# Third cross-attention of a twelve-block network: exponentials in four SBUF buffers, scaled by ScalarE, with the score banks returned earlier

## Chip, cores and metric

The kernel runs on one core of a Trainium2 chip. The metric is the device time of one launch in microseconds (us), the median of several executions.

## What is computed

The program is a network of four layers with three blocks each (cross-attention, attention, feed-forward) on x of 128 sequences x 32 rows x 128, with a context of 128 x 257 x 128. All in f32. The change lies in the cross-attention of the third layer (L2), with 16 heads of 64:

```python
def _L2_xattn_ref(x, context, mask, Wq, Wk, Wv, Wo, bo):
    ...
    q = (x @ Wq).reshape(b, n, h, d)
    k = (context @ Wk).reshape(b, m, h, d)
    v = (context @ Wv).reshape(b, m, h, d)
    sim = jnp.einsum('bihd,bjhd->bhij', q, k) * scale
    ...
    sim = jnp.where(mask[:, None, None, :], sim, neg)
    attn = jax.nn.softmax(sim, axis=-1)
    out = jnp.einsum('bhij,bjhd->bihd', attn, v)
    out = out.reshape(b, n, h * d)
    return out @ Wo + bo
```

## The kernel before

The blocks run one after the other, each with its own programs for TensorE, VectorE, ScalarE and the DMA queue. The engines' queues are in order, and the order is written out by hand; semaphores tie them together. GpSimd works at something else: it runs a recurrence over the 257 context rows (`Memory.scan_group`, L2763 to L2775, seven operations per row) that only the last cross-attention needs. It pauses twice; its second part begins shortly before the stage of this change and ends near its last tiles, its third part begins when the block after this stage has ended.

The stage (`L2Xattn`) works in 32 tiles of 128 rows, which are 4 sequences of 32 rows. Wq and Wk are multiplied into one matrix beforehand, Wv and Wo into another. Each sequence is two halves of 8 heads: half u = 0 to 7 of a tile, sequence u // 2. The scores of a half are 256 rows (8 heads x 32) x 257 keys, so two PSUM banks: banks 0 and 1 for even halves, 2 and 3 for odd ones. In step u of a tile

- TensorE does `scores` of half u + 2 (L3566 adds the mask bias, L3569 the products), in even steps the transposes of a context (L3552), the `transposes` of the probabilities of half u (L3580, bank 4), in even steps `heads` of the sequence before (L3588, bank 7), in step 1 the transpose of the next normalized rows (L3525), in steps 2 to 5 a quarter of the next tile's queries (L3534, bank 5), in step 3 the `output` of the tile before (L3606, L3607), and in step 7 `last_probs` (L3596);
- ScalarE does `exps` of half u + 1 (L3687: two activations with the row sums accumulated), in even steps the copy of the context transposes (L3681), `probs` of half u (L3695, bank 4 to SBUF), in step 1 the copy L3677, in steps 2 to 5 the query copy (L3673);
- VectorE does, in odd steps, the copy of the heads (L3779), in step 4 the residual add (L3784), then `negmax` of half u + 2 (L3749), in even steps a column copy (L3745), then `normalize` of half u + 1 (L3753 the reciprocals, L3758 two scalings from PSUM to the SBUF tile e), in even steps `spread_last` (L3765: the last key's probabilities, spread over columns by a product with a constant, both in SBUF), in step 0 the normalization of the next rows (L3742), and in step 7 `spread_rows` (L3774).

Half numbers above 7 are those of the next tile. The exponentials are written over the scores in their bank. `scores` of half u + 2 waits for the signal `p_r` of half u (its bank has been read by VectorE's scaling), `transposes` for the same signal. `late(i, k, per, n)` says whether a wait has anything to wait for yet.

Of the kernel before, what the change touches and what calls it, by code (L numbers as in the profile page):

```python
# [19 lines left out]
ALU = mybir.AluOpType  # L20
ACT = mybir.ActivationFunctionType
# [3 lines left out]
T = 257  # L25
# [2788 lines left out]
def late(i, k, per, n):  # L2814

    return not isinstance(i, int) or i * per + k >= n
# [550 lines left out]
class L2Xattn(Block):  # L3367
# [8 lines left out]
    def plan(self):  # L3376
# [6 lines left out]
        self.WVO = self.sb("wvo", [P, 16 * P])  # L3383
        self.e = self.sb("e", [P, 2, 2, T])
        self.pt = self.sb("pt", [P, 2, self.KT, 2, 2 * P])
# [116 lines left out]
    def tensor(self, e):  # L3502
# [52 lines left out]
        def scores(i, u, p):  # L3555
            b, half = u // 2, u % 2
            if late(i, u, 8, 2):
                e.wait_ge(self.p_r.sem, self.p_r.at(i, u - 1))
            if half == 0:
# [13 lines left out]
        def transposes(i, u):  # L3573
            e.wait_ge(self.p_r.sem, self.p_r.at(i, u + 1))
            if late(i, u, 8, 1):
                e.wait_ge(self.pt_r.sem, self.pt_r.at(i, u))
            for k in range(self.KT):
                for cc in range(2):
                    a = (2 * k + cc) * P
                    ins = e.transpose(PB[4][:, a:a + P], self.e[:, u % 2, cc, k * P:(k + 1) * P], ident)  # L3580
            ins.then_inc(self.pt_ps.sem, 1)
# [69 lines left out]
    def scalar(self, e):  # L3651
# [31 lines left out]
        def exps(i, u):  # L3683
            e.wait_ge(self.nm_r.sem, self.nm_r.at(i, u + 1))
            for cc in range(2):
                s = PB[2 * (u % 2) + cc][:, 0:T]
                ins = e.activation(s, s, ACT.Exp, bias=self.nm[:, u, cc:cc + 1], accum_out=self.rs[:, u, cc:cc + 1])  # L3687
            ins.then_inc(self.e_r.sem, 1)

        def probs(i, u):  # L3690
# [6 lines left out]
        def tile(i, p, turn, first, last):  # L3697
            for u in range(8):
                ahead = self.half(i, u, 1, last)
                seq = self.seq(i, u // 2, last)  # L3700
                if ahead:
                    exps(*ahead)
                if u % 2 == 0 and seq:
                    copy_context_T(*seq)
                probs(i, u)
                if u == 1 and not last:
                    copy_xnT(i + 1)
                if u in (2, 3, 4, 5) and not last:
                    queries(i + 1, u - 2, 1 - p)
# [10 lines left out]
    def vector(self, e):  # L3720
# [29 lines left out]

        def normalize(i, u):
            e.wait_ge(self.e_r.sem, self.e_r.at(i, u + 1))
            e.reciprocal(self.rs[:, u, :], self.rs[:, u, :]).then_inc(self.rs_r.sem, 1)  # L3753
            e.wait_ge(self.rs_r.sem, self.rs_r.at(i, u + 1))
            if late(i, u, 8, 2):
                e.wait_ge(self.pt_ps.sem, self.pt_ps.at(i, u - 1))
            for cc in range(2):
                ins = e.tensor_scalar(self.e[:, u % 2, cc, :], PB[2 * (u % 2) + cc][:, 0:T], self.rs[:, u, cc:cc + 1], None, ALU.mult)  # L3758
            ins.then_inc(self.p_r.sem, 1)

        def spread_last(i, b):
            e.wait_ge(self.p_r.sem, self.p_r.at(i, 2 * b + 2))
            if b == 0 and late(i, 0, 1, 1):
                e.wait_ge(self.el_ps.sem, self.el_ps.at(i - 1))
            e.tensor_tensor(self.lx[:, 16 * b:16 * b + 16].rearrange("p (c h) -> p c h", h=4),  # L3765
                            self.e[:, :, :, T - 1:T].rearrange("p a c o -> p (a c) o").to_broadcast([P, 4, 4]),
                            n.const("headrow").rearrange("p (o h) -> p o h", o=1).to_broadcast([P, 4, 4]), ALU.mult).then_inc(self.lx_r.sem, 1)
# [20 lines left out]
        def tile(i, p, turn, first, last):  # L3788
            for u in range(8):
# [14 lines left out]
                if ahead:  # L3804
                    normalize(*ahead)
                if u % 2 == 0:
# [11 lines left out]
        for u in range(2):  # L3818
            negmax(0, u)
        normalize(0, 0)  # L3820
        self.tiles(e, tile)
# [347 lines left out]
```

## Time and profile before

| | us |
|---|---|
| median of 3 executions | 4404.01 (4399.98 to 4408.77) |
| profiled execution | 4412.88 |
| its span, first to last instruction | 4411.2 |
| TensorE busy | 3684.4 |
| VectorE busy | 2838.6 |
| GpSimd busy | 2493.7 |
| ScalarE busy | 2276.2 |
| mean granted TensorE clock | 0.941 |

Busy time is the time in which an engine executes something, and matmuls overlap in their pipeline, so it does not say how much an engine could still take. The stage of the change is about a quarter of the span.

### The profile page before, as it was taken

The numbers are of one execution on the slowest core, as the hardware profiler recorded it, in microseconds if no ns is written. First come the engines' busy times: TensorE is split into PE (matmuls) and PEld (weight loads), VectorE is DVE, ScalarE is ACT, GpSimd is POOL, SyncE is SP. The second block draws the span as 40 slices with busy tenths as digits, with TensorE's granted clock in tenths as the row PEclk, the third lists the DMA queues.
The fourth block names the chain that finished last, engine by engine and source line by source line (L and its number), as shares of the span: only waits on it lengthen the run. The fifth ranks groups of instructions, "written<-read, shape, count | busy, mean of one in ns | idle before, by whom it ended". The sixth has DMA issues, their size and how long they took to land.

```text
span 4411.2 us, 82089 instructions
## 1 busy us (share of the span) xinstructions
PE 3684.4 (84%) x25218; PEld 2728.4 (62%) x25218; DVE 2838.6 (64%) x6443; ACT 2276.2 (52%) x5715; POOL 2493.7 (57%) x1869
## 2 busy tenths in 40 slices
PE   6777799999786687887888888888679994877998
PEld 3444466666576577885767667666457773654665
DVE  5666566666776786855666666665965663765655
ACT  6777466666465465634544444444534442443232
POOL 5999999999900000009999999990089997000000
PEclk9999799999899899988999999999889996988999
DMA  5555221122100000011111111111000000000000
GB/s 179 179 181 178 67 65 60 51 65 60 41 7 3 5 14 10 1 44 42 37 37 34 40 31 37 39 32 49 0 17 15 21 21 8 29 0 1 1 0 19
DMA packets 120992, 189.95 MB, mean 43 GB/s; under 512 B 10448, under 2 KB 89168, under 8 KB 119968
## 3 DMA queue, kind: packets, MB, share of 16 engines
q1 hardware_dynamic: 111584, 137.84, 9.5%
q0 software_dynamic: 9280, 50.53, 3.6%
q8 instruction: 65, 1.06, 0.1%
q14 instruction: 63, 0.52, 0.0%
HBM read 133.48 MB, written 54.85 MB: 43 GB/s over the span
## 4 chain that ended last, share of the span: by engine, by line
PE 55%; DVE 16%; POOL 11%; issue 8%; ACT 8%; DVEq 1%; DMA 0%; POOLq 0%; SPq 0%; ACTq 0%
PE banks L3569 5%; PE banks L3588 4%; PE banks L3534 3%; POOL memory L2775 3%; POOL memory_t L2763 3%; PE banks L3606 3%; PE banks L1664 3%; PE banks L1402 2%; PE banks L1665 2%; POOL memory_t L2773 2%; PE banks L3052 2%; PE banks L3039 2%; PE banks L3580 2%; PE banks L3016 2%; PE banks L3566 2%
## 5 line engine op out<-in xcount | busy, mean ns | idle before, releaser
L2763 POOL TENSOR_TENSOR memory_t<-memory,memory_scan 128x1024 f32<-128x1024 f32 x257 | 607.8, 2365 | 1012.4 <-DVE stats L383 995.4
L2775 POOL TENSOR_TENSOR memory<-memory,memory_t 128x1024 f32<-128x1024 f32 x257 | 606.8, 2361 | 20.2
L2773 POOL TENSOR_TENSOR memory_t<-memory_mk,memory_scan 128x1024 f32<-128x1024 f32 x257 | 506.9, 1972 | 20.2
L1402 PEld LDWEIGHTS banks<-w,L_ffn_hidden 128*128 128x128 f32 x2816 | 343.6, 193 | 81.6 <-issue 80.5
L1402 PE MATMUL banks<-w,L_ffn_hidden 128*128 128x128 f32 x2816 | 345.9, 276 | 0.0
L2765 POOL TENSOR_TENSOR memory_t<-memory_t 128x512 f32<-128x512 f32 x257 | 330.6, 1286 | 20.1
L3749 DVE TENSOR_REDUCE L_xattn_negmax<-banks 128x2 f32<-128x514 f32 x256 | 177.1, 692 | 243.6 <-PE banks L3569 242.7
L1391 DVE SCALAR_TENSOR_TENSOR L_ffn_acc<-banks,L_ffn_expertweights,L_ffn_acc 128x128 f32<-128x128 f32 x672 | 189.0, 343 | 201.6 <-PE banks L1402 200.0
L3176 ACT ACTIVATE L_xattn_e<-banks,L_xattn_negmax 128x257 f32<-128x257 f32 x512 | 238.6, 473 | 112.2 <-DVE L_xattn_negmax L3271 108.5
L3569 PE MATMUL banks<-L_xattn_cT,w 128*128 128x257 f32 x1024 | 272.0, 389 | 0.0
L1496 ACT ACTIVATE L_ffn_hidden<-banks,w 128x512 f32<-128x512 f32 x224 | 153.2, 687 | 213.2 <-PE banks L1529 206.3
L3271 DVE TENSOR_REDUCE L_xattn_negmax<-banks 128x2 f32<-128x514 f32 x256 | 176.1, 688 | 127.2 <-PE banks L3039 120.9
L3588 PE MATMUL banks<-L_xattn_pt,L_xattn_cx 128*128 128x512 f32 x512 | 246.6, 605 | 0.5 <-ACT L_xattn_pt L3695 0.5
L3687 ACT ACTIVATE banks<-banks,L_xattn_negmax 128x257 f32<-128x257 f32 x512 | 232.1, 454 | 9.2 <-DVE L_xattn_negmax L3749 8.8
L3758 DVE TENSOR_SCALAR L_xattn_e<-banks,L_xattn_rowsum 128x257 f32<-128x257 f32 x512 | 224.8, 481 | 15.9
L3695 ACT COPY L_xattn_pt<-banks 128x512 f32<-128x512 f32 x256 | 150.1, 586 | 135.5 <-PE banks L3580 119.1
L1529 PE MATMUL banks<-L_ffn_xnT,w 128*128 128x512 f32 x448 | 214.5, 602 | 0.0
L3566 PE MATMUL banks<-L_xattn_mb,L_xattn_onesb 128*128 128x257 bf16 x512 | 100.4, 278 | 126.1 <-DVE L_xattn_e L3758 100.9
L1637 ACT ACTIVATE L_ffn_silu<-banks 128x512 f32<-128x512 f32 x128 | 75.7, 597 | 234.3 <-PE banks L1665 234.2
L3569 PEld LDWEIGHTS banks<-L_xattn_cT,w 128*128 128x128 f32 x1024 | 179.2, 195 | 18.1
L2767 POOL TENSOR_TENSOR memory_t<-memory_t 128x256 f32<-128x256 f32 x257 | 159.6, 621 | 20.2
L3681 ACT COPY L_xattn_cT<-banks 128x256 f32<-128x256 f32 x128 | 47.7, 373 | 237.5 <-PE banks L3552 237.5
(554 smaller groups left out, 9661.3 us busy)
## 6 DMA issues: line engine op xcount, KB each, us to landing
scan_inputs<-memory_og SPq DMA_DIRECT2D x64, 768.0 KB, 3.6
memory_scan<-scan_inputs POOLq DMA_DIRECT2D x64, 768.0 KB, 4.6
L_xattn_cx<-in_context SPq DMA_DIRECT2D x256, 128.0 KB, 2.2
memory_rows<-in_context SPq DMA_DIRECT2D x65, 256.0 KB, 3.8
L_xattn_mb<-mask_bias SPq DMA_DIRECT2D x32, 257.0 KB
w<-in_w_L_xattn SPq DMA_DIRECT2D x1, 4160.0 KB, 13.0
w<-in_w_L_ffn SPq DMA_DIRECT2D x1, 3669.0 KB, 11.6
w<-in_w_L_ffn SPq DMA_DIRECT2D x1, 3076.0 KB, 10.4
```

The source lines that it names most:

```text
L1391: ins = e.scalar_tensor_tensor(out=self.acc[:, j, :], in0=y, scalar=self.cw[p][:, j, x:x + 1], in1=self.acc[:, j, :], op0=ALU.mult, op1=AL ...
L1402: ins = e.matmul(self.net.PB[4 + x % 2][:, j * P:(j + 1) * P], self.h[:, (2 * x + k) % 4, j * P:(j + 1) * P], w[:, a:a + P], start=(k == 0 ...
L1529: e.matmul(PB[n % 4][:, :], w["w1"][:, n * P:(n + 1) * P], self.xnTs[p][:, :], start=True, stop=True)\
L2763: e.tensor_tensor(self.t1[:], self.M[:], ka, ALU.mult).then_inc(c.sem, 1)
L2765: e.tensor_tensor(self.t2[:], self.t1[:, :, :, 0:4], self.t1[:, :, :, 4:8], ALU.add).then_inc(c.sem, 1)
L2773: e.tensor_tensor(self.t1[:], self.mk[:].rearrange("p i (h o) -> p i h o", o=1).to_broadcast(full), ku, ALU.mult).then_inc(c.sem, 1)
L2775: ins = e.tensor_tensor(self.M[:], self.M[:], self.t1[:], ALU.add)
L3176: ins = e.activation(self.e[:, u % 4, cc, :], PB[2 * (u % 2) + cc][:, 0:T], ACT.Exp, bias=self.nm[:, u, cc:cc + 1], accum_out=self.rs[p][: ...
L3569: ins = e.matmul(PB[c][:, 0:T], self.qx[p][:, b, 4 * c:4 * c + 4, :].rearrange("p h s -> p (h s)"), self.cT[b % 2][:, :], start=False, sto ...
L3588: ins = e.matmul(PB[7][:, :], self.cx[p][b][:, k, :], self.pt[:, b % 2, k].rearrange("p c h -> p (c h)"), start=(k == 0), stop=(k == 1))
L3687: ins = e.activation(s, s, ACT.Exp, bias=self.nm[:, u, cc:cc + 1], accum_out=self.rs[:, u, cc:cc + 1])
L3758: ins = e.tensor_scalar(self.e[:, u % 2, cc, :], PB[2 * (u % 2) + cc][:, 0:T], self.rs[:, u, cc:cc + 1], None, ALU.mult)
```

## The change

In `L2Xattn` the SBUF tile e gets four places for halves instead of two. ScalarE's `exps` writes the exponentials there (place u % 4) and no longer over the scores. Ahead of them it waits, if there is anything to wait for, for the transposes of half u - 4 and for `spread_last` of the sequence that had the place. `scores` of half u + 2 waits for the exponentials of half u (`e_r`) instead of `p_r`. VectorE keeps the reciprocals only (`reciprocals`); the two scalings become a function `normalize` of ScalarE, at the beginning of its step u, for half u, in place in e. `transposes` and `spread_last` read place u % 4 and still wait for `p_r`, which ScalarE now gives. The indices of `spread_last` follow.

```diff
--- before.py
+++ after.py
@@ -3381,7 +3381,7 @@
         self.oT = [wbuf[:, (2 + k) * 2048:(3 + k) * 2048].rearrange("p (h t) -> p h t", h=16) for k in range(2)]
         self.A = self.sb("wqk", [P, 16 * P])
         self.WVO = self.sb("wvo", [P, 16 * P])
-        self.e = self.sb("e", [P, 2, 2, T])
+        self.e = self.sb("e", [P, 4, 2, T])
         self.pt = self.sb("pt", [P, 2, self.KT, 2, 2 * P])
         self.cx = [[self.sb(f"cx{k}{b}", [P, self.KT, D]) for b in range(SEQS)] for k in range(2)]
         self.cT = [self.sb(f"cT{k}", [P, T]) for k in range(2)]
@@ -3555,7 +3555,7 @@
         def scores(i, u, p):
             b, half = u // 2, u % 2
             if late(i, u, 8, 2):
-                e.wait_ge(self.p_r.sem, self.p_r.at(i, u - 1))
+                e.wait_ge(self.e_r.sem, self.e_r.at(i, u - 1))
             if half == 0:
                 e.wait_ge(self.cT_r.sem, self.cT_r.at(i, b + 1))
                 e.wait_ge(self.kl_r.sem, self.kl_r.at(i, b + 1))
@@ -3577,7 +3577,7 @@
             for k in range(self.KT):
                 for cc in range(2):
                     a = (2 * k + cc) * P
-                    ins = e.transpose(PB[4][:, a:a + P], self.e[:, u % 2, cc, k * P:(k + 1) * P], ident)
+                    ins = e.transpose(PB[4][:, a:a + P], self.e[:, u % 4, cc, k * P:(k + 1) * P], ident)
             ins.then_inc(self.pt_ps.sem, 1)
 
         def heads(i, b, p):
@@ -3682,10 +3682,21 @@
 
         def exps(i, u):
             e.wait_ge(self.nm_r.sem, self.nm_r.at(i, u + 1))
+            if late(i, u, 8, 4):
+                e.wait_ge(self.pt_ps.sem, self.pt_ps.at(i, u - 3))
+            if late(i, u // 2, 4, 2):
+                e.wait_ge(self.lx_r.sem, self.lx_r.at(i, u // 2 - 1))
             for cc in range(2):
                 s = PB[2 * (u % 2) + cc][:, 0:T]
-                ins = e.activation(s, s, ACT.Exp, bias=self.nm[:, u, cc:cc + 1], accum_out=self.rs[:, u, cc:cc + 1])
+                ins = e.activation(self.e[:, u % 4, cc, :], s, ACT.Exp, bias=self.nm[:, u, cc:cc + 1], accum_out=self.rs[:, u, cc:cc + 1])
             ins.then_inc(self.e_r.sem, 1)
+
+        def normalize(i, u):
+            e.wait_ge(self.rs_r.sem, self.rs_r.at(i, u + 1))
+            for cc in range(2):
+                s = self.e[:, u % 4, cc, :]
+                ins = e.activation(s, s, ACT.Copy, scale=self.rs[:, u, cc:cc + 1])
+            ins.then_inc(self.p_r.sem, 1)
 
         def probs(i, u):
             b, half = u // 2, u % 2
@@ -3698,6 +3709,7 @@
             for u in range(8):
                 ahead = self.half(i, u, 1, last)
                 seq = self.seq(i, u // 2, last)
+                normalize(i, u)
                 if ahead:
                     exps(*ahead)
                 if u % 2 == 0 and seq:
@@ -3748,22 +3760,16 @@
             e.wait_ge(self.s_ps.sem, self.s_ps.at(i, u + 1))
             e.tensor_reduce(self.nm[:, u, :], n.PS[:, 2 * (u % 2):2 * (u % 2) + 2, 0:T], AX.X, ALU.max, negate=True).then_inc(self.nm_r.sem, 1)
 
-        def normalize(i, u):
+        def reciprocals(i, u):
             e.wait_ge(self.e_r.sem, self.e_r.at(i, u + 1))
             e.reciprocal(self.rs[:, u, :], self.rs[:, u, :]).then_inc(self.rs_r.sem, 1)
-            e.wait_ge(self.rs_r.sem, self.rs_r.at(i, u + 1))
-            if late(i, u, 8, 2):
-                e.wait_ge(self.pt_ps.sem, self.pt_ps.at(i, u - 1))
-            for cc in range(2):
-                ins = e.tensor_scalar(self.e[:, u % 2, cc, :], PB[2 * (u % 2) + cc][:, 0:T], self.rs[:, u, cc:cc + 1], None, ALU.mult)
-            ins.then_inc(self.p_r.sem, 1)
 
         def spread_last(i, b):
             e.wait_ge(self.p_r.sem, self.p_r.at(i, 2 * b + 2))
             if b == 0 and late(i, 0, 1, 1):
                 e.wait_ge(self.el_ps.sem, self.el_ps.at(i - 1))
             e.tensor_tensor(self.lx[:, 16 * b:16 * b + 16].rearrange("p (c h) -> p c h", h=4),
-                            self.e[:, :, :, T - 1:T].rearrange("p a c o -> p (a c) o").to_broadcast([P, 4, 4]),
+                            self.e[:, 2 * (b % 2):2 * (b % 2) + 2, :, T - 1:T].rearrange("p a c o -> p (a c) o").to_broadcast([P, 4, 4]),
                             n.const("headrow").rearrange("p (o h) -> p o h", o=1).to_broadcast([P, 4, 4]), ALU.mult).then_inc(self.lx_r.sem, 1)
 
         def spread_rows(i):
@@ -3802,7 +3808,7 @@
                     last_key(*seq)
                 ahead = self.half(i, u, 1, last)
                 if ahead:
-                    normalize(*ahead)
+                    reciprocals(*ahead)
                 if u % 2 == 0:
                     spread_last(i, b)
                 if u == 0 and not last:
@@ -3817,7 +3823,7 @@
             last_key(0, b)
         for u in range(2):
             negmax(0, u)
-        normalize(0, 0)
+        reciprocals(0, 0)
         self.tiles(e, tile)
         copy_heads(TILES - 1, 3, 1)
         add_tile(TILES - 1)
```

## Rows read from the trace of the kernel before

**Rows 1.** The page, part 1: busy us (share of the span) and instructions.

```profile
PE 3684.4 (84%) x25218; PEld 2728.4 (62%) x25218; DVE 2838.6 (64%) x6443; ACT 2276.2 (52%) x5715; POOL 2493.7 (57%) x1869
```

**Rows 2.** Table by stretches: engines' busy us (instructions), granted clock, DMA.

```profile
2120.00:2990.00 870.00, 761.33 (x4579) 598.50 (x4580) 556.15 (x1264) 426.72 (x1293) 798.85 (x600) 0.98 0.12 36
...
2989.33:3020.87 31.54, 28.08 (x175) 22.17 (x173) 17.90 (x48) 16.10 (x49) 0.00 (x0) 1.00 0.06 18
```

**Rows 3.** Timeline of VectorE: the residual adds of tiles 1, 28, 29.

```profile
2100.53 0.29 DVE L3784 TENSOR_TENSOR x<-banks,x 128x128 f32 x1 [3.56 <-PE banks L3607]
...
2989.64 0.29 DVE L3784 TENSOR_TENSOR x<-banks,x 128x128 f32 x1 [3.56 <-PE banks L3607]
...
3021.18 0.29 DVE L3784 TENSOR_TENSOR x<-banks,x 128x128 f32 x1 [3.56 <-PE banks L3607]
```

**Rows 4.** Groups of 2120 to 2990 us: busy us, mean ns | idle before.

```profile
L2763 POOL TENSOR_TENSOR memory_t<-memory,memory_scan 128x1024 f32<-128x1024 f32 x82 | 193.9, 2365 | 5.3
...
L3687 ACT ACTIVATE banks<-banks,L_xattn_negmax 128x257 f32<-128x257 f32 x422 | 191.3, 454 | 7.0 <-DVE L_xattn_negmax L3749 6.7
...
L3758 DVE TENSOR_SCALAR L_xattn_e<-banks,L_xattn_rowsum 128x257 f32<-128x257 f32 x422 | 185.3, 481 | 13.5
...
L2773 POOL TENSOR_TENSOR memory_t<-memory_mk,memory_scan 128x1024 f32<-128x1024 f32 x83 | 163.4, 1969 | 6.5
...
L3765 DVE TENSOR_TENSOR L_xattn_lx<-L_xattn_e,consts 128x16 f32<-128x16 f32 x105 | 110.3, 1050 | 4.8
...
L2765 POOL TENSOR_TENSOR memory_t<-memory_t 128x512 f32<-128x512 f32 x82 | 104.7, 1276 | 6.4
```

**Rows 5.** L3765 over the whole stage: duration ns min/median/max, first and last start.

```profile
L3765 DVE TENSOR_TENSOR L_xattn_lx<-L_xattn_e,consts x128: 176/967/2820, 2022.2 to 3058.1; 128x16 f32<-128x16 f32 x128
```

**Rows 6.** Waits of 2120 to 2990 us: total, times, longest.

```profile
PE banks L3566 <- DVE L_xattn_e L3758: 82.3, 53, 2.0
```

**Rows 7.** Timeline of TensorE, tile without GpSimd: start us, us, engine, line, operation.

```profile
2997.06 0.39 PE L3566 MATMUL banks<-L_xattn_mb,L_xattn_onesb 128*128 128x257 bf16 x2 [0.80 <-ACT w L3673]
...
3002.06 0.31 PE L3596 MATMUL banks<-consts,L_xattn_lx 128*128 128x32 f32 x2
...
3003.72 0.39 PE L3566 MATMUL banks<-L_xattn_mb,L_xattn_onesb 128*128 128x257 bf16 x2 [1.36 <-DVE L_xattn_e L3758]
...
3004.82 0.38 PE L3552 MATMUL banks<-consts,L_xattn_cx 128*128 128x128 f32 x2
...
3005.04 0.60 PE L3580 MATMUL banks<-consts,L_xattn_e 128*128 128x128 f32 x4
...
3005.48 1.88 PE L3588 MATMUL banks<-L_xattn_pt,L_xattn_cx 128*128 128x512 f32 x4
...
3007.20 0.39 PE L3566 MATMUL banks<-L_xattn_mb,L_xattn_onesb 128*128 128x257 bf16 x2
...
3010.30 0.39 PE L3566 MATMUL banks<-L_xattn_mb,L_xattn_onesb 128*128 128x257 bf16 x2 [1.30 <-DVE L_xattn_e L3758]
```

**Rows 8.** Scalings with a column and exponentials into SBUF, on ScalarE elsewhere.

```profile
3822.92 1.70 ACT L2361 ACTIVATE L_attn_qm<-L_attn_rotated,consts 128x256 f32<-128x256 f32 x4 [5.92 <-DVE L_attn_rotated L2277]
...
L2361 ACT ACTIVATE L_attn_qm<-L_attn_rotated,consts 128x256 f32<-128x256 f32 x64 | 27.1, 496 | 5.9 <-DVE L_attn_rotated L2277 5.9
...
L3176 ACT ACTIVATE L_xattn_e<-banks,L_xattn_negmax 128x257 f32<-128x257 f32 x512 | 238.6, 473 | 112.2 <-DVE L_xattn_negmax L3271 108.5
```

**Rows 9.** Timeline of VectorE, same tile: maximum, then reciprocal.

```profile
3001.82 0.69 DVE L3749 TENSOR_REDUCE L_xattn_negmax<-banks 128x2 f32<-128x514 f32 x1 [0.40 <-PE banks L3569]
...
3002.43 0.15 DVE L3753 RECIPROCAL L_xattn_rowsum<-L_xattn_rowsum 128x2 f32<-128x2 f32 x1
```

**Rows 10.** Table by stretches, behind a long spread.

```profile
2944.00:2946.00 2.00, 2.00 (x8) 1.49 (x7) 1.93 (x6) 0.96 (x2) 1.92 (x2) 0.50 0.00 0
```

**Rows 11.** Waits of 3190 to 3760 us.

```profile
POOL memory_t L2763 <- DVE stats L383: 234.9, 1, 234.9
...
PEld banks L3882 <- POOL memory L2775: 44.1, 1, 44.1
```


## Prediction

> **What bounds the kernel now.** The engine table comes first [rows 1]: TensorE is busy 84% of the span, no other engine over two thirds. That average says nothing of the stage that is changed, so the next view is the table by stretches [rows 2]. From 2120 to 2990 us, inside the third cross-attention and with GpSimd's scan beside it, TensorE is busy 761 of 870 us, VectorE 556, ScalarE 427. The stage runs from about 2014 to 3067 us.
>
> The landmark for a tile is the residual add, once per tile [rows 3]. From tile 1 to tile 28 there are 27 tiles in 889.1 us, 32.93 us each, all with GpSimd at work. From tile 28 to 29, with GpSimd idle, it is 31.54 us. The scan beside the stage thus costs 1.39 us per tile.
>
> The waits of the stage say where TensorE idles [rows 6]: the scores (L3566) wait for the scaled exponentials of VectorE, 82 us in 53 waits; some wait for ScalarE's query copy [rows 7]. The timeline of the tile without GpSimd gives them in place [rows 7]. I read start-to-start times there: scores 1.09 us, context transposes 0.22, probability transposes 0.44, heads 1.72 (L3566 at 3003.72, L3552 at 3004.82, L3580 at 3005.04, L3588 at 3005.48, the next scores at 3007.20), queries 0.88, last probabilities 0.22, xn transpose 0.11, output 3.80. With 8, 4, 8, 4, 4, 1, 1 and 1 of them a tile is 27.65 us; the three gaps then have to make the other 3.89 us, and they do: 0.97 ahead of the next tile's half 0 (query copy), 1.44 ahead of half 2 and 1.47 ahead of half 4 (both: the bank waits for VectorE's scaling).
>
> **What the change removes.** Those two gaps, 2.91 us: scores now wait for the exponentials of the half that had the bank, which ended over 1 us before TensorE asks. VectorE loses two scalings per half, 2 x 0.48 us [rows 4]. That alone is worth nothing: in the tile without GpSimd it is busy 17.9 of 31.5 us [rows 2].
>
> **What it adds.** ScalarE gets 16 scalings per tile. This operation does not stand in the stage, but an ACTIVATE with Copy and a scale column, SBUF to SBUF, 256 columns, does in a later one [rows 8]: 496 ns each, four in 1.70 us, so a start every (1.70 - 0.50) / 3 = 0.40 us. A pair holds ScalarE 0.80 us and is done after 0.90 us. Lower bound: the plain copy of 256 columns, 0.37 us each, with a start about every 0.27, 0.54 held and 0.64 to the end. Upper bound: without overlap, 0.99. I take 0.80 and 0.90, since function, memories and scale are the same. Eight pairs add 6.4 us to ScalarE's 16.1 per tile: room, so what counts is the order. The exponentials now land in SBUF; the first cross-attention does that with 473 ns instead of 454 [rows 4, 8], 0.04 us per pair. The four buffers of SBUF and the two new waits of the exponentials (a transposition and a spread, both several steps back) cost nothing: they are done a step or more earlier. No DMA is added or moved, and no bank.
>
> The Trainium skill (ScalarE: Activation LUTs, Rules for kernel authors) says that multiplications belong on VectorE and not on ScalarE. Here the row of VectorE is 481 ns from PSUM and that of ScalarE 496, so the duration alone (16 x 15 ns) would make 0.2 us per tile; by the page the move is a loss, by the rows it turns on the place in the queue.
>
> **The new order, walked through.** I count from the start of the scores of half 7 (step 5). Handovers: start of the maximum to start of the reciprocal 0.61 [rows 9], from there to the scaling 0.25 (VectorE's own scaling follows by 0.19 to 0.29), ScalarE's end to TensorE's start 0.17 and start of the exponentials to reciprocal 1.22 (both read in the tile of [rows 7]).
>
> (a) Step 5: ScalarE first copies queries (from 0.20, holds 0.48), then scales half 5 until 1.58; the transposes start at 1.75 where the scores leave TensorE at 1.09: gap 0.66. (b) Half 0 of the next tile still waits for the query copy: 3.07 to 4.03, gap 0.96, as before. (c) Step 0: the scores of the next half 1 start at 7.50 and are out at 8.76; maximum at 8.79, reciprocal at 9.40, ScalarE is free of the copy of step 7 at 9.71, half 0 is scaled at 10.61, its transposes start at 10.78 where TensorE is ready at 10.56: gap 0.22. (d) Step 2: the spread of sequence 0 (L3765) can start at 13.40 only, as it now waits for ScalarE's scaling of half 1, and the normalization, head copy, maximum and reciprocal stand behind it: the last three start at 13.95, 14.57 and 15.18, half 2 is scaled at 16.33, transposes 16.52 instead of 15.89: gap 0.63. (e) Step 3: scaling behind the query copy, as (a): 0.66. Sum 3.13 us in place of 3.89; with the 0.04 us per pair where they lie on the chain, 3.25. So a tile without GpSimd goes from 31.54 to 30.9, a gain of 0.65 us, not 2.9: the wait moves from scores to transposes.
>
> **With GpSimd.** The spread L3765 takes 0.18 us alone, and 1.05 on average beside the scan, up to 2.82 [rows 4, 5]: 0.87 us more, and in time it ends where an operation of GpSimd ends. Before, the spread of sequence 3 has 0.8 us of slack (in the tile without GpSimd the head copy and the maximum behind it wait 0.42 and 0.40 for TensorE) and that of sequence 0 has 0.40 [rows 9]. The GpSimd operations of a scan step of 10.3 us are 2.36, 2.36, 1.97 and 1.28 us and three shorter ones [rows 4]; a spread that comes at a random moment waits for the rest of one, and beyond a slack of s that is on average the sum of (d - s)^2 / 20.6 over them: 0.31 us for 0.8 and 0.53 for 0.4, 0.85 per tile (and 0.85 for no slack, near the measured 0.87). The rest of the 1.39 are stretches at a granted clock of 0.50 [rows 10], the lower level, 1.2 GHz, a few us after a long gap: nine of about 3.3 us in the stage.
>
> After the change all spreads start later against the queue. Spread 2 starts at 1.77; maximum, reciprocal, scaling of half 6 follow, and from 0.20 us on each delay moves the scaling of half 7 and so spread 3. Spread 3 has 0.43 of slack in all; spread 0 none, by (d). Cost: 0.87 + (0.87 + 0.87 - 0.63) = 1.98 us per tile against 0.85, so 1.1 more. The queue behind the waiting spread is the head copy, the maximum, the reciprocal, and ScalarE waits for the last.
>
> **The sum.** Tiles with the scan, some 29.5: +1.13 - 0.65 = +0.48 us each, +14. Tiles without, 2.5: -1.6. Together +12 us, and nothing else on the way moves: after its second part GpSimd waits 235 us for the end of the stage after this one [rows 11], so it sets no end there; its third part starts at that end, and the last cross-attention waits 44 us for it [rows 11], so a shift passes on whole. The profiled execution is 4412.9 us (span 4411.2), 0.2% over the median of 4404.0; the difference is carried to the median: 4416 us.
>
> **Rivals.** (1) Faster: the spreads fall into the gaps between GpSimd's operations no worse than before. Nothing in the profile fixes their phase, since a scan step of 10.3 us and a tile of 31 to 33 pull at each other. Then the gain is 0.65 x 32 = 21 us (4383). If the gaps, no longer 1.4 us and more but five short ones, also spare the nine low stretches, about half of 9 x 3.3 = 15 us more (4368). If the scaling has the lower price, (a), (c), (d) and (e) shrink by 0.25 each, 1 us per tile: also on this side. (2) Even: gain and added stall cancel, 4404; the two terms, 0.65 and 1.13, are each unsure by 0.5. (3) Lock-in: a spread ends with a GpSimd operation, and the next one, some 5.4 us later, falls at the start of a long one, as after L2775 or L2763. Then it is 1.9 us and not 1.05 twice per tile: 1.7 us more in the worst mix, 1.3 over the stage, 4416 + 38 = 4454. (4) Table loads between Exp and Copy would cost 1.28 us each, hundreds of us; the stage already copies between exponentials and shows one load in all, so I leave this at 1%, within (3). That the banks' wait does go, I do not doubt; that it was all of the gain is what the walk denies. The point from which rival (1) decides: an added stall under 0.65 us per tile.
>
> **How the numbers follow.** Forecast (own range 4408 to 4435) 0.40, rival (1) 0.31, (2) 0.24, (3) 0.05. A measurement of this kernel tells 0.2%, 9 us, from no change. Slower: 0.40 + 0.05; same 0.24; faster 0.31. The range from 4376 to 4450 takes in rival (1) but for its end with all bounds together, and most of rival (3).
>
> **What would show it.** In the profile after: no wait of L3566 for VectorE; instead waits of the transposes (L3580) for ScalarE's scaling, about 0.2 to 0.7 us, four per tile, longer beside the scan; the tile without GpSimd at 30.9 us; ScalarE's scalings at 0.50 us; the spread's start about 0.2 us after ScalarE's scaling with VectorE idle ahead of it. I am wrong if tiles beside the scan are at 32.3 us or less, if the transposes don't wait, or if the low stretches are gone.

## The result: faster, and where it came from

Against the kernel before, the changed kernel takes 4364.4 us in the median of four executions (4353.7 to 4375.8) where the one before takes 4404.6: a ratio of 0.9908, 95% interval 0.9884 to 0.9931. Measured once more beside other kernels (a_again, six executions) it took 4355.2 us against 4407.7, ratio 0.9879 (0.9853 to 0.9905). So it is 0.9 to 1.2% faster, 40 to 53 us, where I had forecast 12 us slower and a range down to 4376. The profiled execution has a span of 4351.9 us, 59 us under that of before.

Below are the engine table of the changed kernel's page (before: [rows 1]) and its table by stretches for the stage beside the scan (before: [rows 2]).

```profile
PE 3689.1 (85%) x25218; PEld 2711.3 (62%) x25218; DVE 2602.5 (60%) x5931; ACT 2459.5 (57%) x6227; POOL 2493.0 (57%) x1869
```

```profile
2120.00:2980.00 860.00, 796.55 (x4787) 607.66 (x4787) 366.79 (x885) 604.05 (x1794) 798.40 (x601) 1.00 0.12 37
```

Over the whole kernel VectorE gave 236 us away and ScalarE took 183. TensorE is now busy 93% of this stretch instead of 88%, and the clock column reads 1.00 where it read 0.98. The stage is where the time went: from its first residual add to its last it took 2068.5 to 3067.1 before and 2061.7 to 3009.0 now, 998.7 and 947.3 us. Of the 59 us of span, 51 lie between these two landmarks, 7 ahead of the first and 1 behind the last.

Timeline of VectorE in the changed kernel, residual adds of tiles 1, 13 to 17 and 28 (before: [rows 3]):

```profile
2093.11 0.29 DVE L3790 TENSOR_TENSOR x<-banks,x 128x128 f32 x1 [3.14 <-PE banks L3607]
...
2466.66 0.29 DVE L3790 TENSOR_TENSOR x<-banks,x 128x128 f32 x1 [3.18 <-PE banks L3607]
...
2497.38 0.29 DVE L3790 TENSOR_TENSOR x<-banks,x 128x128 f32 x1 [3.79 <-PE banks L3607]
...
2528.25 0.29 DVE L3790 TENSOR_TENSOR x<-banks,x 128x128 f32 x1 [3.19 <-PE banks L3607]
...
2559.71 0.29 DVE L3790 TENSOR_TENSOR x<-banks,x 128x128 f32 x1 [3.17 <-PE banks L3607]
...
2591.08 0.29 DVE L3790 TENSOR_TENSOR x<-banks,x 128x128 f32 x1 [3.17 <-PE banks L3607]
...
2933.14 0.29 DVE L3790 TENSOR_TENSOR x<-banks,x 128x128 f32 x1 [3.17 <-PE banks L3607]
```

27 tiles in 840.0 us are 31.11 us each, against 32.93. The single tiles are 30.7, 30.9, 31.5 and 31.4 us, over and over (the five rows in the middle show four of them).

Waits of the changed kernel, 2120 to 2980 us (before: [rows 6]):

```profile
DVE L_xattn_lx L3771 <- ACT L_xattn_e L3698: 285.4, 110, 3.9
...
PE banks L3580 <- ACT L_xattn_e L3698: 38.6, 96, 0.5
...
ACT L_xattn_e L3698 <- DVE L_xattn_rowsum L3765: 15.5, 47, 0.7
...
PE banks L3566 <- ACT w L3673: 21.1, 28, 0.8
```

Scores wait for no scaling any more. The transposes (L3580) wait for ScalarE's scaling (L3698) instead, 96 times, but 0.5 us at the most, where the scores waited up to 2.0. VectorE's spread (L3771, L3765 before) waits 285 us for the same scaling, and that costs little, as will be seen.

Groups of the changed kernel in the same stretch (before: [rows 4]), and the spread over the whole stage with its shortest, middle and longest duration (before: [rows 5]):

```profile
L3691 ACT ACTIVATE L_xattn_e<-banks,L_xattn_negmax 128x257 f32<-128x257 f32 x442 | 203.6, 468 | 0.0
L3698 ACT ACTIVATE L_xattn_e<-L_xattn_e,L_xattn_rowsum 128x257 f32<-128x257 f32 x442 | 201.8, 508 | 16.3 <-DVE L_xattn_rowsum L3765 15.5
...
L3771 DVE TENSOR_TENSOR L_xattn_lx<-L_xattn_e,consts 128x16 f32<-128x16 f32 x110 | 92.8, 844 | 285.4 <-ACT L_xattn_e L3698 285.4
```

```profile
L3771 DVE TENSOR_TENSOR L_xattn_lx<-L_xattn_e,consts x128: 176/764/1572, 2019.6 to 3000.8; 128x16 f32<-128x16 f32 x128
```

The scaling takes 508 ns (the prediction took 496), exponentials into SBUF 468 (it took 473). The spread takes 844 ns on average instead of 1050, and never more than 1.57 us instead of 2.82 (in a_again's profile up to 2.32).

### The profile page after: what moved, and what is told of

Same layout as the page of the kernel before. It is cut to its first block, busy times and chain, and to the rows that moved or that the text cites. A ratio compares the mean times of both kernels' runs of the same rounds, so it can differ in the third digit from the quotient of the medians.

```text
span 4351.9 us, 82567 instructions
## 1 busy us (share of the span) xinstructions
PE 3689.1 (85%) x25218; PEld 2711.3 (62%) x25218; DVE 2602.5 (60%) x5931; ACT 2459.5 (57%) x6227; POOL 2493.0 (57%) x1869
## 4 chain that ended last, share of the span: by engine, by line
PE 54%; DVE 15%; POOL 11%; ACT 10%; issue 8%; DVEq 1%; ACTq 0%; DMA 0%; POOLq 0%; SPq 0%
PE banks L3588 4%; PE banks L3580 3%; POOL memory L2775 3%; POOL memory_t L2763 3%; PE banks L3606 3%; PE banks L3534 3%; PE banks L1664 2%; PE banks L3569 2%; ACT L_xattn_e L3698 2%; PE banks L1402 2%; PE banks L1665 2%; POOL memory_t L2773 2%; PE banks L3052 2%; PE banks L3039 2%; PE banks L3016 2%
## 5 line engine op out<-in xcount | busy, mean ns | idle before, releaser
L3176 ACT ACTIVATE L_xattn_e<-banks,L_xattn_negmax 128x257 f32<-128x257 f32 x512 | 238.6, 473 | 111.7 <-DVE L_xattn_negmax L3271 108.0
L3771 DVE TENSOR_TENSOR L_xattn_lx<-L_xattn_e,consts 128x16 f32<-128x16 f32 x128 | 103.7, 810 | 326.4 <-ACT L_xattn_e L3698 326.4
L3698 ACT ACTIVATE L_xattn_e<-L_xattn_e,L_xattn_rowsum 128x257 f32<-128x257 f32 x512 | 233.8, 508 | 18.1 <-DVE L_xattn_rowsum L3765 17.2
L3691 ACT ACTIVATE L_xattn_e<-banks,L_xattn_negmax 128x257 f32<-128x257 f32 x512 | 235.9, 469 | 1.1 <-DVE L_xattn_negmax L3761 1.1
L3580 PE MATMUL banks<-consts,L_xattn_e 128*128 128x128 f32 x1024 | 160.3, 279 | 46.3 <-ACT L_xattn_e L3698 45.4
L3580 PEld LDWEIGHTS banks<-consts,L_xattn_e 128*128 128x128 f32 x1024 | 115.6, 141 | 93.7 <-issue 81.2
```

Of the source, the lines that this page charges most:

```text
L3176: ins = e.activation(self.e[:, u % 4, cc, :], PB[2 * (u % 2) + cc][:, 0:T], ACT.Exp, bias=self.nm[:, u, cc:cc + 1], accum_out=self.rs[p][: ...
L3580: ins = e.transpose(PB[4][:, a:a + P], self.e[:, u % 4, cc, k * P:(k + 1) * P], ident)
L3691: ins = e.activation(self.e[:, u % 4, cc, :], s, ACT.Exp, bias=self.nm[:, u, cc:cc + 1], accum_out=self.rs[:, u, cc:cc + 1])
L3698: ins = e.activation(s, s, ACT.Copy, scale=self.rs[:, u, cc:cc + 1])
```

## The experiments

In the names a is the changed kernel and b the one before. All times of tiles are from the profiles, of which each kernel has one; means are over the 27 tiles between the adds of tiles 1 and 28; "stage" is from its first residual add to its last, 998.7 us before and 947.3 after.

**The scan kept out of the stage (b_alone, a_alone).** GpSimd's second part starts only behind the block after this one.

```diff
-    PAUSES = [(28, "L1_ffn"), (54, "L2_attn")]
+    PAUSES = [(28, "L2_attn")]
```

> The kernel before with GpSimd's scan kept out of the whole stage (its second part begins only after the next block), so the total is some 500 to 900 us longer and only the tile counts. Both theories: every tile 31.5 us as the one tile without GpSimd, no stretch at the lower clock. If tiles still come out near 32.9, the 1.39 us per tile are not from the scan at all.

> The changed kernel with the scan kept out of the stage in the same way. The theory of the walk (the part of the prediction without GpSimd is right, the part with it wrong): tile 30.8 to 30.9 us, so 0.65 less than the kernel before under the same condition, 21 us over the stage. Rival, that the walk itself missed a gain: 30.2 us or less, so that most of the 1.8 us per tile seen beside the scan are there without it too.

Residual adds of tiles 2 and 29, first of b_alone, then of a_alone:

```profile
2130.34 0.29 DVE L3784 TENSOR_TENSOR x<-banks,x 128x128 f32 x1 [3.56 <-PE banks L3607]
...
2984.66 0.29 DVE L3784 TENSOR_TENSOR x<-banks,x 128x128 f32 x1 [3.55 <-PE banks L3607]
```

```profile
2122.18 0.29 DVE L3790 TENSOR_TENSOR x<-banks,x 128x128 f32 x1 [4.13 <-PE banks L3607]
...
2951.16 0.29 DVE L3790 TENSOR_TENSOR x<-banks,x 128x128 f32 x1 [4.12 <-PE banks L3607]
```

854.3 and 829.0 us for 27 tiles: 31.64 and 30.70 us. The change is worth 0.94 us per tile without the scan, 30.6 us in the times (5361.7 and 5331.1, one execution each). And the scan costs the kernel before 1.29 us per tile and the changed one 0.41. Neither of the two has a stretch at the lower clock in the stage. TensorE's timeline of a_alone shows the walk's gaps in place; the walk counts from the scores of half 7, here 2893.80:

```profile
2893.80 0.39 PE L3566 MATMUL banks<-L_xattn_mb,L_xattn_onesb 128*128 128x257 bf16 x2
...
2895.51 0.65 PE L3580 MATMUL banks<-consts,L_xattn_e 128*128 128x128 f32 x4 [0.47 <-ACT L_xattn_e L3698]
...
2897.81 0.39 PE L3566 MATMUL banks<-L_xattn_mb,L_xattn_onesb 128*128 128x257 bf16 x2 [0.75 <-ACT w L3673]
...
2904.53 0.65 PE L3580 MATMUL banks<-consts,L_xattn_e 128*128 128x128 f32 x4
...
2910.15 0.65 PE L3580 MATMUL banks<-consts,L_xattn_e 128*128 128x128 f32 x4 [0.31 <-ACT L_xattn_e L3698]
...
2914.97 0.65 PE L3580 MATMUL banks<-consts,L_xattn_e 128*128 128x128 f32 x4 [0.47 <-ACT L_xattn_e L3698]
```

The walk had 1.75, 4.03, 10.78 and 16.52, and 21.31 for (e) (16.52 + 0.44 + 1.72 + 0.88 + 1.75, by its own prices); the trace has 1.71, 4.01, 10.73, 16.35 and 21.17.

**The spread as copies (b_quad, a_quad).** Four copies of one operand, 32 partitions x 4, in place of one product.

```diff
-            e.tensor_tensor(self.lx[...], self.e[...].to_broadcast([P, 4, 4]), n.const("headrow")..., ALU.mult)
+            for q in range(4):
+                r = slice(32 * q, 32 * q + 32)
+                ins = e.tensor_copy(self.lx[r, 16 * b:16 * b + 16].rearrange("p (c h) -> p c h", h=4)[:, :, q], self.e[r, ..., T - 1]...)
```

> The kernel before with the spread of the last key's probabilities done as four copies of one operand, each on a quarter of the partitions (same values), instead of one product of two operands in SBUF. Theory that the product is what waits for GpSimd: no spread over 1 us, tile beside the scan 31.5 to 31.7 us, no low-clock stretches, 35 to 42 us faster than before (about 4365). Rival, that the spread's wait is harmless and something else of the scan costs 1.39: tile stays near 32.9, same time as before.

> The changed kernel with the same edit. Theory: tile beside the scan 30.9 to 31.1 us instead of 31.13, so a further gain of 0 to 8 us only, and the difference to the previous kernel with the same edit is the 0.65 us per tile, 15 to 25 us. Rival, that the changed kernel still pays about 1 us per tile for its spreads: a further 25 us or more.

Both theories fell: 4598.1 and 4591.3 us, ratios 1.0445 (1.0416 to 1.0474) and 1.0424 (1.0400 to 1.0449). The copies of b_quad, shortest, middle, longest:

```profile
L3767 DVE COPY L_xattn_lx<-L_xattn_e x512: 158/168/2892, 2021.8 to 3243.7; 32x4 f32<-32x4 f32 x171
```

A copy of one operand is held by the scan as the product was, up to 2.89 us, and now there are four per spread. The stage takes 1174 us in b_quad and 1173 in a_quad. That is evidence for what a held spread costs, but not the one I was after: nothing was taken away.

**The spread on ScalarE (b_act, a_act).** The same four copies, behind the exponentials of odd steps.

```diff
                     exps(*ahead)
+                if u % 2:
+                    spread_last(i, u // 2)
```

> The kernel before, with the spread of the last key's probabilities moved from VectorE to ScalarE as four small copies (same values) behind the exponentials of each odd step, and four SBUF buffers for the scaled exponentials so that nothing waits for the spread. Scores still wait for VectorE's scaling. Theory that the spread beside the scan costs the kernel before some 1.3 us per tile and the low-clock stretches: tile 31.3 to 31.8 us with the scan too, no stretch at 0.50, 35 to 42 us faster than before, that is as fast as the changed kernel. Rival, that the gain of the changed kernel comes from the early return of the banks alone: less than 10 us.

> The changed kernel with the same spread on ScalarE. Theory that its spreads cost it only 0.4 us per tile (31.13 beside the scan, 30.70 alone), and that ScalarE pays about 0.5 us per spread which partly lands on the chain: tile 30.4 to 31.0, 5 to 15 us faster than the changed kernel. If the wait of the spread for ScalarE on VectorE's queue held more than that: 30.2 or less.

b_act takes 4400.7 us, ratio 0.9993 (0.9979 to 1.0006), a_act 4369.4, ratio 0.9917 (0.9895 to 0.9938): neither gains on its parent. The copies take 0.19 us each on ScalarE and nothing holds them, but they cost there what they saved: a_act's tiles are 31.4 and 31.7 us, and 19 of b_act's 27 are 32.1 or 32.2, with the scan and behind its end. The other eight of b_act take 32.4 to 34.8 us, four of them with a stretch at the lower clock, where before had nine; the mean is 32.58. In all eight another operation is held: the normalization of the next rows, SBUF to SBUF, behind the spread of sequence 0 in VectorE's queue. The prediction has it in the queue, but at its own length only. It took 1.4 to 2.1 us in these eight tiles and 1.25 at the most in the others. Here it is in b_act, then in the kernel before (shortest, middle, longest):

```profile
L3755 DVE TENSOR_SCALAR L_xattn_xn<-x,mean,rstd x32: 336/488/2097, 1994.9 to 2999.5; 128x128 f32 x30, 128x128 f32<-128x128 f32 x2
```

```profile
L3742 DVE TENSOR_SCALAR L_xattn_xn<-x,mean,rstd x32: 333/335/2325, 1988.8 to 3007.1; 128x128 f32 x30, 128x128 f32<-128x128 f32 x2
```

So the held spread is only one maker of long waits and low stretches; the scores' wait of up to 2.1 us is there without it (b_act, 2120 to 2900 us):

```profile
PE banks L3566 <- DVE L_xattn_e L3773: 75.4, 48, 2.1
```

**The early return undone (a_hold).**

```diff
-                e.wait_ge(self.e_r.sem, self.e_r.at(i, u - 1))
+                e.wait_ge(self.p_r.sem, self.p_r.at(i, u - 1))
```

> The changed kernel, but scores wait for the scaled exponentials as before, so the banks come back late; scaling stays on ScalarE. Theory: the scores ahead of halves 2 and 4 wait for ScalarE's scaling and the transposes stand behind them, some 1.3 us each where the gap was 0.2 to 0.6, and steps 3 and 5 add their part: tile 33.5 to 36, 40 to 120 us slower than the changed kernel. Rival, that the early return is not what the gain hangs on: within 10 us of the changed kernel.

a_hold takes 4552.7 us, ratio 1.0329 (1.0305 to 1.0354), a stage of 1132 us. Waits of a_hold, 2120 to 2900 us:

```profile
PE banks L3566 <- ACT L_xattn_e L3698: 169.4, 104, 2.0
...
PEld banks L3566 <- ACT L_xattn_e L3698: 95.9, 83, 1.7
```

That is worse than I thought by half: without the early return the scaling on ScalarE loses 188 us on the changed kernel.

**The scaling left on VectorE (a_dve).** Buffers and early return are as in the changed kernel, and ScalarE's scaling is out; the two scalings follow the reciprocal on VectorE, in place in SBUF.

```diff
             e.reciprocal(self.rs[:, u, :], self.rs[:, u, :]).then_inc(self.rs_r.sem, 1)
+            e.wait_ge(self.rs_r.sem, self.rs_r.at(i, u + 1))
+            for cc in range(2):
+                s = self.e[:, u % 4, cc, :]
+                ins = e.tensor_scalar(s, s, self.rs[:, u, cc:cc + 1], None, ALU.mult)
```

> The changed kernel with the early return and four buffers, but the scaling stays on VectorE, in place in SBUF. If VectorE's scaling in SBUF takes its 0.48 us and isn't held by GpSimd: tile about 30.5 to 31.3, like the changed kernel. Theory after the run with the copies of one operand, that a one-operand operation of VectorE from SBUF to SBUF is held too: scalings beside the scan up to 2.9 us, 16 per tile, tile 36 us or more, over 150 us slower than before.

a_dve takes 4599.3 us, ratio 1.0443 (1.0421 to 1.0465); its profile is of an execution of 4565.7. The scaling of a_dve, 512 of them, then the kernel's stretch table with the clock at 0.92:

```profile
L3761 DVE TENSOR_SCALAR L_xattn_e<-L_xattn_e,L_xattn_rowsum x512: 334/1424/2994, 2019.5 to 3222.7; 128x257 f32<-128x257 f32 x171
```

```profile
2120.00:2900.00 780.00, 605.07 (x3269) 443.46 (x3267) 736.76 (x909) 303.98 (x929) 726.16 (x547) 0.92 0.10 33
```

Not held, this form is faster than from PSUM (334 ns against 481); over the stage it takes 1424 in the middle. The Trainium skill (GPSIMD Engine Reference, Key points) says that GpSimd shares its SBUF interfaces with VectorE, and that they contend where VectorE runs in a 2-port mode or has two inputs in SBUF. The runs agree as far as they go: the spread has two inputs in SBUF and is held; the scaling out of SBUF, shorter at 334 ns than the 481 from PSUM, is held too, while the one from PSUM took 489 at the longest beside the scan. Which mode VectorE ran in stands in no trace.

The same profile has seven tiles behind the scan's end, and there this order is the fastest of all:

```profile
2987.37 0.29 DVE L3787 TENSOR_TENSOR x<-banks,x 128x128 f32 x1 [3.82 <-PE banks L3607]
...
3189.13 0.29 DVE L3787 TENSOR_TENSOR x<-banks,x 128x128 f32 x1 [3.82 <-PE banks L3607]
```

That is 28.82 us per tile, where the changed kernel without the scan has 30.70 and the one before 31.64. So it is only beside the scan that ScalarE is the better place for the scaling.

**The changed kernel again, and with later spreads (a_again, a_late).** a_late:

```diff
-                if u % 2 == 0:
+                if u in (1, 3, 5, 6):
                     spread_last(i, b)
```

> The changed kernel itself once more, for a second profile and more times. Theory of the favourable phase: the tiles beside the scan repeat 31.4, 31.5, 30.7, 30.9 us again, as they follow the scan's rows three to a tile, and no stretch is at the lower clock. Rival: another phase, tiles of 31 to 34 us, and the 22 us between the fastest and the slowest of its times lie there.

> The changed kernel with the spreads of sequences 0 to 2 one step later in VectorE's order, behind the reciprocal, where the scaled half is already there; that of sequence 3 stays. Theory that 0.6 us of gap in step 2 come from the spread ahead of head copy and maximum: tile 30.1 to 30.5 alone, 30.4 to 31.2 beside the scan, 0 to 20 us faster than the changed kernel. Rival, that the scaling's place on ScalarE sets the tile: no difference.

a_again: 4355.2 us, and in its profile the tiles are 31.4, 30.7, 30.9 and 31.3 in the same order, mean 31.09, no stretch at the lower clock. a_late: 4355.3 us, ratio 0.9876 (0.9851 to 0.9902), mean tile 31.07. That is no difference, as the rival had it, and the spread of sequence 0 takes 1.28 us on average there instead of 0.28. The two profiles of the changed kernel, of executions of 4353.7 and 4357.2 us, have the stage in 947.3 and 946.6 us; where its slower executions, up to 4376, lose their time is not shown.

**Another length of the scan's row (a_long, a_short, b_long).** a_long and b_long do one operation twice, as below. a_short leaves out half the columns of one addition of the scan, so only its times are of use.

```diff
             e.wait_ge(c.sem, c.next(i))
+            e.tensor_tensor(self.mk[:], self.t1[:, :, :, 0], self.t1[:, :, :, 1], ALU.add).then_inc(c.sem, 1)
+            e.wait_ge(c.sem, c.next(i))
```

> The changed kernel with one operation of 0.42 us done twice in every row of GpSimd's scan, so a row of the scan takes about 10.5 us instead of 10.05. If tiles are locked to three rows: a tile of 32.4 to 32.6 us on average. If the phase runs free: 31.0 to 31.6 us as now, but with a pattern that drifts. The third part of the scan is some 20 us longer, which shows in the total, so the tile is what counts.

> The changed kernel with one addition of the scan on half its columns (the other half is left out), so a row takes about 9.85 us and three rows with their share of the load gap 30.5, less than the 30.7 us of a tile alone. If tiles are locked to the scan: 30.7 to 30.9, with the spread of sequence 0 short. If not: spreads at all phases and tiles of 31.1 to 32 us.

> The kernel before with one operation of 0.42 us done twice in every row of the scan, a row of 10.5 us. If its 1.29 us per tile beside the scan are made by gaps of 2 us and more and the lower clock behind them at any phase: tiles of 32.4 to 33.4 us on average, with several stretches at 0.50. If they were an accident of the phase: 31.6 to 32.0 us and at most two such stretches. The third part of the scan is some 20 us longer, which shows in the total, so the tile is what counts.

GpSimd's timeline in the changed kernel, the first operation of a row and that of the twelfth row behind it:

```profile
2438.36 2.37 POOL L2763 TENSOR_TENSOR memory_t<-memory,memory_scan 128x1024 f32<-128x1024 f32 x1
...
2562.79 2.37 POOL L2763 TENSOR_TENSOR memory_t<-memory,memory_scan 128x1024 f32<-128x1024 f32 x1
```

Twelve rows in 124.4 us; four tiles in 124.4 (2466.66 to 2591.08 above). The changed kernel runs locked to the scan, three rows a tile. With a longer or a shorter row the lock is gone: tiles of 30.7 to 32.8 us (a_long) and of 30.7 to 34.0 (a_short) in changing order, means 31.38 and 31.33. So a free phase costs 0.6 to 0.7 us per tile over 30.70, the locked one 0.4. Luck in the phase is worth 0.25 us per tile, 7 us over the stage, and not the 1.57 us between the forecast cost of 1.98 and the measured 0.41. b_long has a mean of 32.81 us, nine stretches at 0.50 in its 27 tiles and a stage of 998.6 us: the cost of before does not hang on the scan's own row length.

The free tiles also show what a single held operation costs. First a tile of a_short, 31.85 us long, with nothing held but the spread of sequence 0; then one of a_long, 32.70 us, with the normalization held:

```profile
2695.95 0.29 DVE L3790 TENSOR_TENSOR x<-banks,x 128x128 f32 x1 [3.21 <-PE banks L3607]
...
2713.09 1.79 DVE L3771 TENSOR_TENSOR L_xattn_lx<-L_xattn_e,consts 128x16 f32<-128x16 f32 x1 [1.39 <-ACT L_xattn_e L3698]
...
2727.80 0.29 DVE L3790 TENSOR_TENSOR x<-banks,x 128x128 f32 x1 [4.13 <-PE banks L3607]
```

```profile
2203.43 0.29 DVE L3792 TENSOR_TENSOR x<-banks,x 128x128 f32 x1 [3.47 <-PE banks L3609]
...
2220.96 2.51 DVE L3756 TENSOR_SCALAR L_xattn_xn<-x,mean,rstd 128x128 f32 x1
...
2236.13 0.29 DVE L3792 TENSOR_TENSOR x<-banks,x 128x128 f32 x1 [3.33 <-PE banks L3609]
```

Spread 0 was held 1.61 us beyond its 0.18 and the tile lost 1.15, so it has 0.46 us of slack.

**Spread 3 alone on ScalarE (a_mix).**

```diff
                     exps(*ahead)
+                if u == 7:
+                    spread_last3(i)
```

> The changed kernel with the spread of sequence 3 alone on ScalarE, four small copies behind the exponentials of step 7, where ScalarE then waits for the transposes; spreads 0 to 2 stay on VectorE. Theory that beside the scan only spread 3 is on the chain, beyond 0.7 to 0.8 us: every tile 30.7 us with the scan as without, so 0.43 us per tile less, 8 to 14 us faster than the changed kernel (about 4344). Rival, that another spread takes over the loss: 31.0 us or more and no difference.

a_mix takes 4364.5 us, ratio 0.9906 (0.9890 to 0.9923), tiles of 30.8 to 31.5, mean 31.08: that is no gain. It is the same mean as in a_again and a_late, twelve rows for four tiles; when one spread is taken out, the tile slips against the scan until others are held (sequence 1 takes 1.27 us on average instead of 0.98, sequence 0 takes 0.53 instead of 0.28). That the three arrangements with the original scan have 31.07, 31.08 and 31.09 us, where twelve rows are four times 31.10, is why I call it a lock.

## Why the prediction was wrong

**What bounds the kernel; what is removed.** Right. The scores' two gaps of 1.4 us are gone, and what is left of the scores' waits is the query copy, 21 us before and after.

**What is added.** Right: 508 ns per scaling, two in 0.91 us; ScalarE has the room.

**The walk without the scan.** Right in the size of every gap to 0.2 us, not in the reason of (d), as shown below; the sum was a little off. I gave 30.9 from 31.54, and a_alone and b_alone have 30.70 and 31.64. The walk itself had 30.78; the 0.12 us for exponentials into SBUF that I put on top was not on the chain, and the one tile that I took for the kernel before was 0.1 us short of its mean. The gain is 0.94 us per tile and not 0.65.

**With GpSimd: the step that failed.** "Cost: 0.87 + (0.87 + 0.87 - 0.63) = 1.98 us per tile against 0.85." Measured: 0.41 us against 1.29, and of the 1.29 at most 0.70 are lost clock. Three things in it were wrong.

First, the sum took each spread at its average and at a random moment. They aren't independent: a held spread moves the tile against the scan, and where three rows are a little more than a free tile the two lock. In the lock spread 0 takes 0.28 us and not 1.05. But with rows of another length a free phase costs 0.6 to 0.7 us only, so this is the smaller part.

Second, the slacks, which are the larger part. I had charged spread 2 beyond 0.2 us and spread 3 beyond 0.43 in all. In the changed kernel spread 2 takes 1.26 us in one tile, and spread 3 still starts 7.59 us after the scores of half 7, where a_alone, with nothing held, has 7.46 (2901.26). The rows are of the changed kernel, tile 29, then of a_alone:

```profile
2937.18 0.39 PE L3566 MATMUL banks<-L_xattn_mb,L_xattn_onesb 128*128 128x257 bf16 x2
```

```profile
2938.80 1.27 DVE L3771 TENSOR_TENSOR L_xattn_lx<-L_xattn_e,consts 128x16 f32<-128x16 f32 x1 [3.86 <-ACT L_xattn_e L3698]
...
2944.77 1.56 DVE L3771 TENSOR_TENSOR L_xattn_lx<-L_xattn_e,consts 128x16 f32<-128x16 f32 x1 [1.38 <-ACT L_xattn_e L3698]
```

```profile
2901.26 0.18 DVE L3771 TENSOR_TENSOR L_xattn_lx<-L_xattn_e,consts 128x16 f32<-128x16 f32 x1 [1.32 <-ACT L_xattn_e L3698]
```

With spread 3 at 1.55 us the tile is 31.4 to 31.5, at 1.0 to 1.1 it is 30.8 to 30.9, at 0.35 it is 30.7: it costs what it has beyond 0.9, a slack of 0.7, and in the locked kernel this is nearly the whole 0.4 us. Spread 0, to which I gave no slack by (d), has 0.46. That agrees with a_late: its spread 0 stands behind the reciprocal, and still the transposes of step 2 wait 0.31 us for ScalarE, as in a_alone. The spread was not what set that gap.

The 54 tiles of a_long and a_short bear these slacks out, as a sum fitted to them: what a tile has over 30.70 us is, to 0.17 us in each, the delay by spread 3 beyond 0.72, by spread 0 beyond 0.46 (or, where the normalization is held, by both together beyond 0.3) and by spread 2 beyond 1.0. On average this gives 0.15 us for spread 3, 0.26 for spread 0, 0.19 for the tiles with a held normalization and 0.06 for spread 2, where the prediction had 0.87 for spread 0, 1.11 for spreads 2 and 3, and nothing for the normalization.

Third, the low-clock stretches. In the kernel before, each of the nine stretches at a granted clock of 0.50, that is 1.2 GHz, begins in or just behind a TensorE gap of 1.86 to 2.03 us. Here is one in its timeline, ahead of [rows 10]: the gaps, and then scores of 1.92 us that take 1.03 otherwise:

```profile
2939.38 0.33 PE L3525 MATMUL banks<-consts,L_xattn_xn 128*128 128x128 f32 x1 [1.13 <-DVE L_xattn_xn L3742]
2941.64 0.61 PE L3566 MATMUL banks<-L_xattn_mb,L_xattn_onesb 128*128 128x257 bf16 x2 [1.94 <-DVE L_xattn_e L3758]
2942.05 1.92 PE L3569 MATMUL banks<-L_xattn_cT,w 128*128 128x257 f32 x4
```

Counted over 2120 to 2990 us the nine last 37.5 us, two of them twice as long as the rest, and so take 18.8 us of full-speed time, up to 0.70 per tile. The nine tiles with such a stretch have a mean of 34.88 us, the 18 others 31.96, so 29 of the 35 us that the scan costs before lie in a third of the tiles. I named the stretches' end only in rival (1), at half of 30 us, and left it out of the sum. In the profiles of the changed kernel, a_again, a_late, a_long, a_short, a_mix, a_act and a_alone the stage has none, and its 27 tiles have no gap of TensorE over 1.4 us. b_alone has none either: its tiles have the gaps of before, but 1.46 us at the most. With the early return undone (a_hold) there are seven in the 27 tiles, with gaps of up to 1.96 us, and a_quad, which has the early return but gaps of up to 3.7 us, has 25. That the long gaps bring them is thus shown by their coming and going together, not by an experiment of its own.

The sum that the runs make, per tile: 0.94 from the gaps, at most 0.70 from the clock, and the rest of 1.82, at least 0.18, from stalls that cost less. Over the stage: 963.5 us in b_alone and 934.8 in a_alone, a gain of 28.7; the scan adds 35.2 before and 12.5 after, 22.7 more; together the 51.4 us of the result. How the 22.7 divide between clock and stalls stays open, as some of the lost clock may have lain behind other waits.

**Rivals and chances.** Rival (1) is what happened in two of its parts: spreads that cost no more than before, and low stretches spared. Its third, a lower price of the scaling, did not come. I gave it 0.31, priced it at 4383 and 4368 and cut its end off the range. It was to decide from an added stall under 0.65 us per tile; with the measured gain that point is 0.94, and the added stall is negative, under both. Rival (2) is excluded by both intervals. In (3), the lock-in is there, but not where it costs most. Nor do the spreads settle where they are held least: their mean is 0.84 us in the lock and 0.71 and 0.72 in a_long and a_short. They settle where spread 0 and the normalization are hardly held (0.28 and at most 0.67 us) and the rest falls on spreads with more slack. That it fell out so was luck, worth the 7 us above. Of the table loads (4) there is none beyond the one of the stage.

## What to carry to other kernels

When a wait moves from one place of an in-order queue to another, walk the queues with durations of the trace; it gave every gap to 0.2 us. But follow each queue on until a delay is used up, and do not add average stalls of one contended resource as if each came at random: ask which of them lie in slack, and whether two loops of nearly equal period will lock. List every operation of the kind that is held, not only the one that caught the eye: here a normalization that is held in few tiles cost about as much as a spread. Count lost clock as a term of its own: this change replaced two gaps of 1.4 to 2 us by five of 0.1 to 0.8 us and got it back on top. And ask on which neighbour the choice hangs: without the scan the scaling was better left on VectorE.

## What the runs showed of the hardware

Beside GpSimd's operations of up to 2.37 us (products of 128 x 1024), several VectorE operations that read and write SBUF alone were held up to 3.0 us, and small ones too: products of two operands of 128 x 16 (176 ns to 2820), copies of one operand of 32 x 4 (168 ns in the middle, 2892 at the longest), scalings of 128 x 257 (334 ns at the shortest, 1424 in the middle, 2994 at the longest), the normalization of 128 x 128 (332 to 3034, the longest in a_short). In the kernel before and the changed one a held operation ended 0.03 us (median) behind the end of one of GpSimd's. Not every operation from SBUF to SBUF was held: reciprocals of 128 x 2 (168 ns at the longest), copies of one column (147) and the statistics of 128 x 128 (297) never were. The same scaling from PSUM into SBUF was never held (473 to 490 ns), nor was ScalarE: 492 to 539 ns for the scaling from SBUF to SBUF in the same place, and 180 to 201 for the 32 x 4 copies. Beside the scan the move of the scaling from PSUM to SBUF thus only paid together with its move to ScalarE: a_dve has the first alone and is 195 us slower than before, the changed kernel has both and is 40 to 53 faster.
